# Routing of a top-2 expert layer: running counts in three batches inside the attention, token lists in a table in HBM

## The diff under test

Routing is moved out of the stage behind the attention. It runs in three batches, when the logits of the first 5, the first 7 and all 8 batch elements are there, as pieces of the attention's slots: VectorE chooses the two experts (`softmax`, `choose`), TensorE counts within the batch on top of the counts of the batches before (`count`), and VectorE gets each token's place in a table with 2048 rows for each expert (`places`). GpSimd scatters (token, gate) pairs of 8 bytes into that table in HBM, two indirect transfers for each 128 tokens (`listed`). Before that the table is filled with the numbers of a spare row. Behind the attention only the tiles' experts and rows in the table are worked out, and SyncE loads each tile's list of 128 pairs. `hits`, `fact` and `found` are gone; the gathered rows get three buffers in place of two and are asked for four tiles ahead in place of three. The loads of half of w1 and of w2 are issued one expert at a time over many slots. The bias of the attention's output is added to x in place, the mask's rows are loaded ahead of the other rows, the two halves of `v` swap slots, the bias b1 is turned in the attention, and some buffers share the memory of the exponentials' ring (whose seventh and eighth use wait for them).

```diff
+PART = NT * P
+LIST_ROWS = -(-((E - 1) * PART + N_TILES * P) // P) * P
+
+BATCH_ENDS = (5, 7, 8)
+FAR = 3e38
 SELF, CROSS = 0, 1
+W1_AT, W1_EVERY, W2_AT = 231, 3, (246, 249, 262, 265, 278, 279, 280, 281)
+AFTER_BATCH = ((39, "softmax"), (39, "soft_exp"), (40, "choose"), (42, "count"), (42, "gate_exp"), (43, "gates"), (43, "places"))
+
+LISTED_AT, LISTED_EVERY = 44, 2
 AFTER = ((8, "o_move", 0), (16, "o_move", 1), (18, "ot", 0), (21, "ot", 1), (23, "cturn"), (26, "proj_a"),
...
         for table, lag in (((SELF_AT, CROSS_AT)[a], 0), (BOTH_AT, 0), ((AFTER_SELF, AFTER_CROSS)[a], LAG), (AFTER, LAG)):
-            for at, *piece in table:
+            for at, *piece in table + (AFTER_BATCH if table is AFTER_CROSS and n + 1 in BATCH_ENDS else ()):
                 if piece[0] != "x" or n > 1:
                     put(at + lag, *piece)
-    slots[len(ORDER) * H + 1].pieces.append(("weights", SELF, 0))
-    slots[len(ORDER) * H + 2].pieces.append(("weights", SELF, 1))
+        if a == CROSS and n + 1 in BATCH_ENDS:
+            _, tiles = batch_of(n)
+            for t in range(tiles.start, tiles.stop):
+                put(LISTED_AT + LAG + LISTED_EVERY * (t - tiles.start), "listed", t)
+    for e in range(E):
+        slots[W1_AT + W1_EVERY * e].pieces.append(("w1_rest", SELF, e))
+        slots[W2_AT[e]].pieces.append(("w2", SELF, e))
     return [slots[at] for at in range(first, last)]
 
 
 
-RING = ("turn", "qk", "v", "stack", "max", "ot", "cturn", "proj", "rturn", "logits")
+RING = ("turn", "qk", "v", "stack", "max", "ot", "cturn", "proj", "rturn", "logits", "b1", "count")
...
@@ -409,21 +446,20 @@
                 sp.wait_ge(m.s_normed[2], n + 1)
                 sp.dma_start(out_t[:, n * T:(n + 1) * T, :], m.rows_of(n)).then_inc(m.s_out, 16)
                 sp.dma_start(rows_t[:, n * T:(n + 1) * T, :], m.rows_sb[:, :, :]).then_inc(m.s_rows, 16)
-            elif name == "weights" and n == 0:
-                for w in range(2):
-                    sp.wait_ge(m.s_write[w], 16 * PARTS * len(ORDER))
-                sp.wait_ge(m.s_v_cross, B)
-                for e in range(E):
-                    sp.dma_start(m.w1_sb[1][:, e, :], w1[e, P:2 * P, :]).then_inc(m.s_w1, 16)
-            elif name == "weights":
-                u = (len(ORDER) - 2) * H - 1
-                sp.wait_ge(m.b_full[u % B_RING], u // B_RING + 1)
-                w2_load(range(0, 2))
-    u = (len(ORDER) - 1) * H - 1
-    sp.wait_ge(m.b_full[u % B_RING], u // B_RING + 1)
-    w2_load(range(2, 4))
-    sp.wait_ge(m.s_values, len(ORDER) * H)
-    w2_load(range(4, E))
+            elif name == "w1_rest":
+                if n == 0:
+                    for w in range(2):
+                        sp.wait_ge(m.s_write[w], 16 * PARTS * len(ORDER))
+                    sp.wait_ge(m.s_v_cross, B)
+                sp.dma_start(m.w1_sb[1][:, n, :], w1[n, P:2 * P, :]).then_inc(m.s_w1, 16)
+            elif name == "w2":
+
+                if n < E - 2:
+                    u = (len(ORDER) - STACKS + n // 2 + 1) * H - 1
+                    sp.wait_ge(m.b_full[u % B_RING], u // B_RING + 1)
+                else:
+                    sp.wait_ge(m.s_values, len(ORDER) * H)
+                sp.dma_start(m.w2_sb[:, n, :, :], w2[n].rearrange("(c p) d -> p c d", p=P)).then_inc(m.s_w2, 16)
     sp.wait_ge(m.s_out, 16 * B)
     sp.wait_ge(m.s_zero, 32)
 
...
+
+    def count(piece, n):
+
+        b, tiles = batch_of(n)
+        many = tiles.stop - tiles.start
+        pe.wait_ge(m.s_chosen, b + 1)
+        bank = fill(piece)
+        pe.matmul(bank[:, 0:many * E], m.upper[:, :], m.chosen[:, tiles, :].rearrange("p t e -> p (t e)"),
+                  start=True, stop=False)
+        for t in range(many - 1):
+            pe.matmul(bank[:, (t + 1) * E:many * E], m.ones[:, :],
+                      m.chosen[:, tiles.start + t:tiles.start + t + 1, :].broadcast_to([P, many - 1 - t, E]),
+                      start=False, stop=False)
+        pe.matmul(bank[:, 0:many * E], m.ones[:, :], m.before[:, b:b + 1, :].broadcast_to([P, many, E]),
+                  start=False, stop=True).then_inc(m.fills(piece), 1)
 
...
     def exponentials(u):
         act.wait_ge(m.b_full[u % B_RING], u // B_RING + 1)
+        if u == P_RING - 2:
+            act.wait_ge(m.s_setup_pe, 1)
+        if u == P_RING - 1:
+            act.wait_ge(m.s_zero, 32)
+            act.wait_ge(m.s_blank, 16 * -(-LIST_ROWS // P // P))
         if u >= P_RING:
             act.wait_ge(m.s_values, (u - P_RING) // TOGETHER * TOGETHER + TOGETHER)
...
+    def softmax(n):
+
+        b, tiles = batch_of(n)
+        if b == 0:
+            v.wait_ge(m.s_route_const, 1)
+        src = m.logits[:, tiles, E:E + L]
+        v.wait_ge(*m.emptied(("logits", CROSS, n)))
+        chain.done(v.tensor_reduce(m.most[:, tiles], src, AXX, ALU.max))
+        v.wait_ge(chain.sem, chain.n)
+        v.tensor_tensor(m.lang[:, tiles, 0:L], src, over(m.most[:, tiles], L), ALU.subtract).then_inc(m.s_exp_in, 1)
+
+    def choose(n):
+
+        b, tiles = batch_of(n)
+        many = tiles.stop - tiles.start
+        lang, pair, z, work = m.lang[:, tiles], m.pair[:, tiles], m.z[:, tiles], m.work[:, tiles]
+        stat, recip, second = m.most[:, tiles], m.recip[:, tiles], m.second[:, tiles]
+        order = m.order[:, :].rearrange("p (a e) -> p a e", a=1).broadcast_to([P, many, E])
+        v.wait_ge(m.s_exp, 2 * b + 1)
+        chain.done(v.tensor_reduce(stat, lang[:, :, 0:L], AXX, ALU.add))
+        then(v.reciprocal, recip, stat)
+        then(v.tensor_tensor, lang[:, :, 0:L], lang[:, :, 0:L], over(recip, L), ALU.mult)
+        then(v.tensor_tensor, pair, lang[:, :, 0:L], lang[:, :, 1:L + 1], ALU.add)
+        v.wait_ge(chain.sem, chain.n)
+        for e in range(0, E, L):
+            chain.done(v.scalar_tensor_tensor(out=z[:, :, e:e + L], in0=pair, scalar=0.1,
+                                              in1=m.logits[:, tiles, e:e + L], op0=ALU.mult, op1=ALU.add))
+        then(v.tensor_reduce, stat, z, AXX, ALU.max)
+        then(v.tensor_tensor, z, z, over(stat, E), ALU.subtract)
+        for k in range(TOPK):
+            if k == 0:
+                then(v.scalar_tensor_tensor, out=work, in0=z, scalar=0.0, in1=order, op0=ALU.is_equal, op1=ALU.mult)
+            else:
+                then(v.scalar_tensor_tensor, out=z, in0=m.hot[:, 0, tiles], scalar=-FAR, in1=z, op0=ALU.mult,
+                     op1=ALU.add)
+                then(v.tensor_reduce, second, z, AXX, ALU.max)
+                v.wait_ge(chain.sem, chain.n)
+                v.tensor_tensor(work, z, over(second, E), ALU.is_equal).then_inc(m.s_exp_in, 1)
+                v.wait_ge(m.s_exp_in, 2 * b + 2)
+                chain.done(v.tensor_tensor(work, work, order, ALU.mult))
+            then(v.tensor_reduce, stat, work, AXX, ALU.max)
+            then(v.tensor_tensor, m.hot[:, k, tiles], work, over(stat, E), ALU.is_equal)
+        v.wait_ge(chain.sem, chain.n)
+        v.tensor_tensor(m.chosen[:, tiles], m.hot[:, 0, tiles], m.hot[:, 1, tiles], ALU.add).then_inc(m.s_chosen, 1)
+
+    def gates(n):
+
+        b, tiles = batch_of(n)
+        gate = [m.entry[:, k, tiles, 1] for k in range(TOPK)]
+        v.wait_ge(m.s_chosen, b + 1)
+        chain.done(v.tensor_reduce(m.batch[:, :], m.chosen[:, tiles, :].rearrange("p t e -> p e t"), AXX, ALU.add))
+        v.wait_ge(m.s_exp, 2 * b + 2)
+        chain.done(v.tensor_scalar(m.total[:, tiles], m.ratio[:, tiles], 1.0, None, ALU.add))
+        then(v.tensor_tensor, m.before[:, b + 1, :], m.before[:, b, :], m.batch[:, :], ALU.add)
+        m.routed = chain.n
+        then(v.reciprocal, gate[0], m.total[:, tiles])
+        then(v.tensor_tensor, gate[1], m.ratio[:, tiles], gate[0], ALU.mult)
+
+    def places(piece, n):
+
+        _, tiles = batch_of(n)
+        many = tiles.stop - tiles.start
+        rank = m.rank[:, tiles]
+        v.wait_ge(*m.filled(("count", CROSS, n)))
+        v.tensor_tensor(rank, m.bank_of(("count", CROSS, n))[:, 0:many * E].rearrange("p (t e) -> p t e", e=E),
+                        m.part[:, :].rearrange("p (a e) -> p a e", a=1).broadcast_to([P, many, E]),
+                        ALU.add).then_inc(m.frees(("count", CROSS, n)), 1)
+        v.wait_ge(*m.emptied(("count", CROSS, n)))
+        chain.done(v.tensor_tensor(m.where[:, :, tiles], m.hot[:, :, tiles],
+                                   rank.rearrange("p (a t) e -> p a t e", a=1).broadcast_to([P, TOPK, many, E]),
+                                   ALU.mult))
+        then(v.tensor_reduce, m.place_f[:, :, tiles], m.where[:, :, tiles], AXX, ALU.add)
+        v.wait_ge(chain.sem, chain.n)
+        v.tensor_copy(m.place[:, :, tiles], m.place_f[:, :, tiles]).then_inc(m.s_place, 1)
+
...
+    def listed(n, t):
+
+        b, tiles = batch_of(n)
+        if t == tiles.start:
+            if b == 0:
+                pool.wait_ge(m.s_blank, 16 * -(-LIST_ROWS // P // P))
+            pool.wait_ge(m.s_place, b + 1)
+        for k in range(TOPK):
```

(170 more changed lines are left out.)

236 lines of the change are left out of this document (100 added, 136 removed).

## The program it belongs to

```python
def _L0_ffn_ref(x, router_w, router_b, lang_w, lang_b, w1, b1, w2, b2):
    lang_probs = jax.nn.softmax(x @ lang_w.T + lang_b, axis=-1)          # 4 languages
    lp_pad = jnp.pad(lang_probs, ((0, 0), (0, 0), (0, 1)))
    idx = jnp.arange(NUM_EXPERTS) % NUM_LANGS
    expert_weights = lp_pad[..., idx] + lp_pad[..., idx + 1]
    router_logits = x @ router_w.T + router_b + 0.1 * expert_weights     # 8 experts
    router_probs = jax.nn.softmax(router_logits, axis=-1)
    top_p, top_i = jax.lax.top_k(router_probs, TOP_K)                    # 2 of 8
    top_p = top_p / top_p.sum(axis=-1, keepdims=True)
    h = jax.nn.gelu(jnp.einsum('bsd,edh->bseh', x, w1) + b1, approximate=False)
    expert_out = jnp.einsum('bseh,ehd->bsed', h, w2) + b2
    sel = jnp.take_along_axis(expert_out, top_i[..., None], axis=2)
    return (top_p[..., None] * sel).sum(axis=2)
...
x = x + _L0_attn_ref(_layernorm(x), ...)
x = x + _L0_xattn_ref(ctx_1024, ctx_1024, _layernorm(x), mask, W_fc)
x = x + _L0_ffn_ref(_layernorm(x), ...)
```

## Baseline

| | before |
|---|---|
| time, median of 3 runs | 784.0 us (783.76 to 787.07) |
| profiled execution: time, span | 790.79 us, 788.7 us |
| busy PE / DVE / ACT / POOL | 666.2 / 477.5 / 400.6 / 331.6 us |
| 420 to 460 us: busy PE / DVE | 9.2 / 25.2 us of 40, granted clock 0.50 |
| 600 to 700 us: busy PE / DVE / ACT / POOL | 98.9 / 59.4 / 45.8 / 60.1 us of 100, granted clock 1.00 |

### Profiler output for the unedited kernel

How to read it: one execution, slowest core, us unless ns; L and a number is a source line. 1 busy time by engine, 2 the same in 40 slices (tenths; PEclk the granted TensorE clock), 3 DMA queues, 4 the chain that set the end, 5 groups by cost and what they waited for, 6 DMA issues and landing times.

```text
span 788.7 us, 17358 instructions
## 1 busy us (share of the span) xinstructions
PE 666.2 (84%) x5466; PEld 533.9 (68%) x5466; DVE 477.5 (61%) x1124; ACT 400.6 (51%) x866; POOL 331.6 (42%) x499
## 2 busy tenths in 40 slices
PE   4476798989989999999872159999999999999996
PEld 3354575766657666667541158988899999999896
DVE  2296687675868878777314756555565656565621
ACT  3343657574766777777631024534444444444341
POOL 3223325153443464631111024654566666656632
PEclk9797999997999999999986559999999999999999
DMA  4647357576465778764826401212112121212121
GB/s 122 133 106 151 97 127 162 132 162 149 124 152 135 162 163 181 177 145 112 291 87 211 136 20 26 35 31 36 34 30 40 30 40 28 39 32 39 31 33 22
DMA packets 50798, 78.17 MB, mean 99 GB/s; under 512 B 6220, under 2 KB 44344, under 8 KB 47640
## 3 DMA queue, kind: packets, MB, share of 16 engines
q1 hardware_dynamic: 42936, 66.57, 34.8%
q0 software_dynamic: 7488, 10.23, 8.0%
q10 hardware_dynamic: 288, 0.26, 0.1%
HBM read 54.48 MB, written 22.16 MB: 97 GB/s over the span
## 4 chain that ended last, share of the span: by engine, by line
PE 30%; DMA 21%; issue 16%; POOL 16%; DVE 8%; SPq 5%; ACT 3%; DVEq 0%; POOLq 0%; ACTq 0%
DMA x_rows<-rows,tokens 10%; POOL out L1306 8%; PE attention_psum L521 6%; PE attention_psum L481 5%; DMA weights<-neg_rows 4%; POOL x_rows L1297 4%; PE attention_psum L494 4%; PE attention_psum L550 3%; PE experts_psum L1046 3%; SPq L393 3%; DMA xs<-in_x 2%; PE attention_psum L447 2%; PE experts_psum L1060 2%; PE attention_psum L453 2%; DMA out<-y_gated,tokens 2%
## 5 line engine op out<-in xcount | busy, mean ns | idle before, releaser
L742 DVE TENSOR_REDUCE neg_max<-attention_psum 128x2 f32<-128x512 f32 x256 | 167.4, 684 | 57.7 <-PE attention_psum L481 57.0
L621 ACT ACTIVATE weights<-attention_psum 128x512 f32<-128x512 f32 x256 | 149.3, 596 | 67.7 <-PE attention_psum L494 66.6
L1046 PE MATMUL experts_psum<-xT,w1t 128*128 128x128 f32 x1248 | 148.9, 278 | 0.0
L1046 PEld LDWEIGHTS experts_psum<-xT,w1t 128*128 128x128 f32 x1248 | 145.4, 195 | 0.1
L1060 PE MATMUL experts_psum<-weights,hidT 128*128 x624 | 141.0, 379 | 0.0
L1103 ACT ACTIVATE hidT<-experts_psum,b_sb 128x128 f32<-128x128 f32 x312 | 89.4, 368 | 89.6 <-PE experts_psum L1046 89.5
L1297 POOL DMA_INDIRECT x_rows<-rows,tokens x39 | 108.7, 2787 | 55.1 <-DVE tokens L1251 44.4
L1060 PEld LDWEIGHTS experts_psum<-weights,hidT 128*128 128x128 f32 x624 | 115.7, 190 | 14.1
L1306 POOL DMA_INDIRECT out<-y_gated,tokens x39 | 72.1, 1850 | 125.4 <-DVE y_gated L1275 87.9
L481 PE MATMUL attention_psum<-weights 99*128 99x256 bf16 x512 | 103.0, 285 | 23.4 <-DVE neg_max L742 9.4
L494 PE MATMUL attention_psum<-weights 102*128 102x256 bf16 x512 | 100.6, 279 | 7.2 <-DMA weights<-maxT 6.0
(11 more groups left out here) (177 smaller groups left out, 798.6 us busy)
## 6 DMA issues: line engine op xcount, KB each, us to landing
parts<-weights SPq DMA_DIRECT2D x96, 128.0 KB
weights<-parts SPq DMA_DIRECT2D x32, 384.0 KB
weights<-parts SPq DMA_DIRECT2D x32, 256.0 KB
weights<-in_L_ffn_w SPq DMA_DIRECT2D x8, 1024.0 KB, 11.9
weights<-parts SPq DMA_DIRECT2D x32, 128.0 KB
w_sb<-in_L_ffn_w SPq DMA_DIRECT2D x8, 512.0 KB, 3.7
weights<-in_L_ffn_w SPq DMA_DIRECT2D x8, 512.0 KB, 6.9
xs<-in_x SPq DMA_DIRECT2D x8, 256.0 KB, 8.3
```

What stands on the lines that cost most here:

```text
L621: act.activation(m.p[:, u % P_RING, :], m.b_bank[u % B_RING], ACT.Exp, scale=SCALE[ORDER[u // H][0]]).then_inc(m.b_free[u % B_RING], 1)
L742: v.tensor_reduce(m.neg_max[:, :, h:h + 1], m.a_bank[u % A_RING].rearrange("p (t k) -> p t k", t=T), AXX, ALU.max, negate=True).then_inc(m ...
L1046: last = pe.matmul(r.hT_bank[j % 2][:, c * P:(c + 1) * P], r.w1t[j % 2][:, k, c * P:(c + 1) * P], r.xT[j % 2][:, k, :], start=(k == 0), st ...
```

## Expected

The prediction took the hand-over and the TensorE-bound expert stage to set the end. From 784 us it took 29 for the tiles and 4 for the hand-over, nothing for attention: 751 us, range 730 to 772.

## Timing with the edit

The kernel now needs 3.0% less time.

The changed kernel takes 760.5 us, median of 4 runs (757.01 to 763.29); the kernel before took 783.88 us on the same chip (4 runs, 781.26 to 787.07). The ratio is 0.9698, 95% interval 0.9644 to 0.9752: about 24 us less.

What follows compares the result with a forecast made beforehand.

Steps and rivals of the forecast that it cites:

- TensorE bounds the expert stage: Expert stage: TensorE sets the time, 311.9 us or 8.0 us a tile; without token-finding matmuls a tile takes 7.25 us.
- 29 us from the tiles: 39 expert tiles: without the token search, 39 x 7.25 = 283 us is expected, 29 us less.
- the lead and the ring: Expert tiles' gathers: a ring of three and one more tile of lead, counted within the 29 us less.
- 4 us from the hand-over: Hand-over from attention to experts, 41 us: small VectorE steps and search go, last batch's work comes; net gain only 4 us.
- a little: GpSimd in attention: the first batch's 20 transfers take 26 us and slightly delay the sixth and seventh contexts' roots.
- Nothing from attention: Attention: no gain counted; VectorE work grows some 8 us a batch near its end, against earlier, smaller weight loads.
- The sum: Whole kernel: 784 - 29 - 4 = 751 us, range 730 to 772.
- The way to the other side: GpSimd's lists: at 3.1 us each, 28 put 87 us ahead of last roots and lists; about 800 us; slower 0.05.
- as estimated (1.3): GpSimd's indirect list transfers: about 1.3 us each, estimated from a gather's best case of 0.96 us.

## Afterwards

### Why the prediction was right, and where its terms were off

The main cause of the gain is the token search that no longer runs in the 39 expert tiles. With the search's work put back into the tiles of the changed kernel, and the gathers' two buffers and three tiles of lead, but all else of the change kept, the time was 0.997 of the kernel before, where the change took 0.9698: about 21 of the 24 us (the two ratios are known to about 0.003 and 0.005). In the traces the expert stage went from 301.4 us with that work to 280.1 us without; the 16 small matmuls a tile on TensorE, put back alone, make 16.8 us of these 21.3. All the rest of the change together, the moved routing, the table and the loads, is then worth 0.003, which the timed runs cannot tell from nothing.

- **TensorE bounds the expert stage: right after the change, before it in part.** The prediction read from the end of the old trace that a tile without search takes 7.25 us. After the change a tile takes just that, and TensorE is busy for the whole of 600 to 700 us. Before it, waits for gathered rows were a part of the tile too, as the next point shows.
- **29 us from the tiles: right in kind, too large.** The term was 8.0 - 7.25 us a tile, with 8.0 from the length of the old stage, and it looked sound because the 16 matmuls' busy time, shared out, is 0.70 us a tile. Both readings were high. Put back by themselves the matmuls cost 0.44 us a tile and 16.8 us in the stage. The Trainium skill, "Perfetto Trace Analysis", section "Identifying the Most-Contended Engine", warns that matmul busy time does not show how close TensorE is to its peak, because pipelined matmuls look smaller in a trace; here busy time misled too, but the other way, with 0.54 us shown for 16 matmuls where the next began 0.40 us after their start. The length of the stage, 312 us, came from one execution that took 790.79 us, above every timed run of its chip; with the search rebuilt the stage took 301.4 and 302.4 us in executions of 778.5 and 785.26 us. The other 10 us stand in that one trace as rows that landed late: TensorE waited for rows 8.8 us in 18 waits between 480 and 760 us, against 0.2 us in one with the search rebuilt, and a tile took 8.12 us there on the mean, against 7.82. One tile alone took 11.2 us, with a wait of 1.73 us and a granted clock of 0.73 from 750 to 755 us. Why the gathers landed late in that trace is open: a wait of each gather for its search, put back too, added only 1.0 us.
- **VectorE's compare and the longer gathers: nearly off the path.** The prediction counted the lead and the ring as part of the gain. With the compare and the short lead alone put back, the gathers held GpSimd 1.98 us in place of 0.98, and the stage grew by 2.1 us only; with the whole search they held it 2.94 us and the stage grew by 4.5 us beyond the matmuls' 16.8. In these kernels and the kernel before, a gather that begins inside the compare ends 0.84 to 0.89 us after the compare's end (one in 1.10 us), whether it began 0.06, 0.21 or 1.16 us into it; one that begins 0.3 to 0.7 us ahead of it takes 1.0 to 1.3 us. So the hold is the rest of the compare and not a slower gather. The Trainium skill, "SBUF — State Buffer", section "SBUF: two separate sides", says that VectorE and GpSimd share a pair of memory ports under an exclusive lock, which a VectorE instruction with two inputs in SBUF takes too against a GpSimd instruction that reads SBUF; the compare has two such inputs, and the traces agree with a lock, by these 0.84 to 0.89 us. That it is the gather's reading of its token numbers that is held is not shown.
- **4 us from the hand-over: not seen.** The prediction let the first batch's lists delay the layer norm roots of the sixth and seventh contexts "a little". They delayed the sixth's by 4.4 us and the seventh's by 7.6 us (its statistics were ready at 410.2 us, it started at 417.8, behind list transfers on GpSimd), and the second batch's count, which waits for its choice, then stood ahead of the last context's projection on TensorE, which does its pieces in a fixed order too. The last root came at 437.41 us in place of 416.94. Of these 20.5 us, 5.2 were there already when the seventh context's statistics were ready, as attention ended later; 7.6 are its wait behind the lists; and 7.7 came between the last two roots, among them 3.8 of TensorE's wait for the second batch's choice and 1.4 behind four of its lists. In that stretch TensorE also ran at a granted clock of 0.50, that is 1.2 GHz (422 to 430 us), after it had been busy for 0.4 of the 8 us ahead of it, and the last projection's eight matmuls took 3.63 us in place of 1.99.
- **Where the expected gain of the moved routing went.** What the shorter tail saved, 50.1 - 31.6 = 18.5 us, was spent ahead of it, and in the two traces the experts start 2 us later than before. Five traced kernels with the same code up to there started them anywhere from 465.8 to 471.4 us, against 466.8 in the one trace of before, so a loss is not shown; a gain of 4 us does not appear. With the lists of the first batch's last four tiles and the whole second batch moved behind the roots, the last root came 10.6 us earlier and the first up-projection 4.1 us: the next bound, stores of rows that were issued among weight loads (two took 15.6 and 18.1 us), was close behind.
- **Nothing from attention: open within a few microseconds.** The last values started 5.2 us later after the change, at 412.4 us. But in six traced kernels with the same three batches (the changed one and five variants of it) they started anywhere from 407.4 to 414.0 us; before the change it was 407.2, and with all routing moved behind the attention 404.0. So the routing inside the attention costs something like 3 to 10 us there, and one trace of before doesn't say what the rest of the change gives back; the weight loads in small pieces were not tried by themselves.
- **The sum.** The prediction added 29 us from the tiles and 4 from the hand-over to 33; about 21 us came from the search and nearly nothing from the hand-over, 24 measured. The time, 760.5 us, is 9.5 us above the 751 forecast and inside 730 to 772.
- **The three batches do pay.** With one batch the 32 list transfers stand one behind the other after the last logits, and the first up-projection came 17.0 us later; the timed runs put it at about 9 us, with intervals that just overlap.
- **The way to the other side did not come.** A time of about 800 us asked for 3.1 us a list transfer; the transfers hold GpSimd 0.96 us and follow each other every 1.27 us, as estimated (1.3) from the best case of a gather.

### What to carry to other kernels

Price work that leaves a bound engine by the distance between two repeats of the loop, with and without it, and not by its busy time; and take the length of a stage from an execution whose time is near the median. Before work is moved into the shadow of another stage, follow each engine's fixed order: here the moved lists stood ahead of the very layer norm roots that the last routing waits for, and the hand-over did not get shorter. Undoing a queue's order moves the bound to the next branch, so look at how far behind that one is before counting on the whole gap.

### What was not expected of the hardware

An indirect scatter of 128 pairs of 8 bytes holds GpSimd as long as a gather of 128 rows of 1 KB, 0.96 and 0.98 us, when VectorE's compare does not run beside it. The compare does not slow a gather by a factor but holds it back until its own end: the gather took 1.98 us with the compare put back, 2.94 us with the whole search and 3.10 us in the kernel before, and with one exception (1.10 us) it ended 0.84 to 0.89 us after the compare whenever it began inside it. The last scatter and its landing took 5.43 us, almost twice the 2.79 us of the gather in the same chain.
